# Four graph layers on 16 batches: the order of the first batch's loads, transposes and layer 1 source rows

## What was changed

For batch 0 alone, SyncE stores and spreads the source row of layer 0 ahead of the transposes, and issues both transposes ahead of the weight loads. The adjacency is cast and transposed in halves by source columns j, so the first half holds tiles 0 to 3 whole, and units 0 to 3 wait for it alone. The source rows of layer 1 come from two products with `x1T` into `kp`, ahead of the projection, instead of eight transposes of `st1` behind it. The first section has tables of its own; in them `prepare_rest` stands behind the norm of layer 0, the turn of the self weights between units 6 and 7, the first pair of ramps ahead of the cuts, and GpSimd's load of batch 1's adjacency ahead of the power of the norm. Sections 15, 16 and 17 share one stage; the order in them and in all the other sections is unchanged.

```diff
@@ schedule: the first section gets a stage of its own (for sections 0 to 14 the numbers are the old ones)
-        STAGE = (0, 0, 0, 0, 0, 0, 0, 0, 0, 0, 0, 0, 0, 0, 0, 0, 0, 1, 1)
-        STEPS = 109
+        STAGE = (0, 1, 2, 3, 3, 3, 3, 3, 3, 3, 3, 3, 3, 3, 3, 3, 4)
+        STEPS = 201
@@ the new tables of the first section (entries of -1 left out)
 ON_PE
+    project0=[2, 3, 4], turn0=[0, 1], top0=5, spread0=6, unit0=[7, 8, 9, 10, 11, 12, 13, 15],
+    self_weights=14, turn1=16, sources1=17, project1=18, maxima1=19, spread1=20
 ON_ACT
+    turn0=[0, 1], project0=[2, 3, 4], exps0=5, prepare0=6, unit0=[7, ..., 14], turn1=15, sources1=16,
+    project1=17, exps1=18, ramps_ahead=[19, 24], cut1=[20, 21], cut1_second=[22, 23]
 ON_DVE
+    top0=0, most0=1, maximum0=2, shift0=3, z0=4, unit0=[5, ..., 12], finish0=13, norm0=14, prepare=15,
+    top1=16, maxima1=17, shifts1=18, columns1=[19, 20], cut1=[21, 22], cut1_third=[23, 24]
 ON_POOL
+    adjacency=0, rstd0=1
 ON_SP
+    store_sources=0, sources_ahead=[1, 2, 3]
@@ SyncE
             load_x(0)
+            store_row(0)
+            spread_row(0)
             sp.wait_ge(a_first_half, 16)
-            sp.dma_start_transpose(AT[:, 0, :, 0:HALF], adj_dram[0:HALF, :]).then_inc(at_first_half, 16)
+            sp.dma_start_transpose(AT[:, 0, 0:T // 2, :], adj_dram[:, 0:HALF]).then_inc(at_first_half, 16)
+            sp.wait_ge(a_loaded.sem, a_loaded.of(0))
+            sp.dma_start_transpose(AT[:, 0, T // 2:T, :], adj_dram[:, HALF:N]).then_inc(at_ready.sem, 16)
             load(self_w, L2_gnn_self_w, w1_loaded)
...
-            sp.wait_ge(a_loaded.sem, a_loaded.of(0))
-            sp.dma_start_transpose(AT[:, 0, :, HALF:N], adj_dram[HALF:N, :]).then_inc(at_ready.sem, 16)
...
-                if n is not None and s == at["store_row"]:
+                if n is not None and n > 0 and s == at["store_row"]:
                     store_row(n)
-                if n is not None and s == at["spread_row"]:
+                if n is not None and n > 0 and s == at["spread_row"]:
                     spread_row(n)
@@ GpSimd
-            pool.dma_start(adj_dram[0:HALF, :], first[0:HALF, :]).then_inc(a_first_half, 16)
-            pool.dma_start(adj_dram[HALF:N, :], first[HALF:N, :]).then_inc(a_loaded.sem, 16)
+            pool.dma_start(adj_dram[:, 0:HALF], first[:, 0:HALF]).then_inc(a_first_half, 16)
+            pool.dma_start(adj_dram[:, HALF:N], first[:, HALF:N]).then_inc(a_loaded.sem, 16)
@@ TensorE, layer0_unit
                     if b == 0:
                         pe.wait_ge(at_first_half, 16)
-                    pe.wait_ge(at_ready.sem, at_ready.of(b))
+                    else:
+                        pe.wait_ge(at_ready.sem, at_ready.of(b))
...
+                if b == 0 and jt == T // 2:
+                    pe.wait_ge(at_ready.sem, at_ready.of(b))
@@ TensorE, layer1_sources
+                if b == 0:
+                    pe.wait_ge(weights_ready, 1)
+                    pe.wait_ge(x1T_ready.sem, x1T_ready.of(b))
+                    for n in range(2):
+                        last = pe.matmul(kp[0:H1, n, :], rhs1[:, D:D + H1], x1T[:, n * HALF:(n + 1) * HALF], start=True,
+                                         stop=True)
+                    last.then_inc(s1_made.sem, 1)
+                    return
@@ ScalarE, layer1_sources
-                copy(s1_rows, fp_pair[0:H1, :]).then_inc(s1_copied.sem, 1)
+                copy(s1_rows, (fp_pair if b else kp_pair)[0:H1, :]).then_inc(s1_copied.sem, 1)
@@ VectorE, layer0_unit
-                if jt == 0:
-                    if b == 0:
-                        dve.wait_ge(at_first_half, 16)
+                if jt == 0 and b == 0:
+                    dve.wait_ge(at_first_half, 16)
+                if jt == (T // 2 if b == 0 else 0):
                     dve.wait_ge(at_ready.sem, at_ready.of(b))
```

More of the change, by code:

```diff
@@ L389, in graph_stack @@
         SECTIONS = ((-1,), (0,), (1,), (2,), (3,), (4,), (5,), (6,), (7,), (8,), (9,), (10,), (11,), (12,), (13,),
-                    (14,), (15,), (16,), (17,))
-        STAGE = (0, 0, 0, 0, 0, 0, 0, 0, 0, 0, 0, 0, 0, 0, 0, 0, 0, 1, 1)
-        STEPS = 109
+                    (14,), (15, 16, 17))
+        STAGE = (0, 1, 2, 3, 3, 3, 3, 3, 3, 3, 3, 3, 3, 3, 3, 3, 4)
+        STEPS = 201
         ON_PE = [
+            (dict(maxima1=19, maxima3=-1, project0=[2, 3, 4], project1=18, project2=-1, project3=-1, scores3=[-1, -1,
+                 -1, -1, -1, -1, -1, -1, -1, -1, -1, -1, -1, -1, -1, -1], self2=-1, self_weights=14, shift3=-1,
+                 sources1=17, spread0=6, spread1=20, sum1=[-1, -1, -1, -1, -1, -1, -1, -1], sum2=[-1, -1, -1, -1, -1,
+                 -1, -1, -1], top0=5, turn0=[0, 1], turn1=16, turn2=-1, turn3=-1, turn_back=-1, unit0=[7, 8, 9, 10,
+                 11, 12, 13, 15], unit1=[-1, -1, -1, -1, -1, -1, -1, -1, -1, -1, -1, -1, -1, -1, -1, -1, -1, -1, -1,
+                 -1, -1, -1, -1, -1, -1, -1, -1, -1, -1, -1, -1, -1], values3=[-1, -1, -1, -1, -1, -1, -1, -1, -1, -1,
+                 -1, -1, -1, -1, -1, -1]),),
             (dict(maxima1=93, maxima3=43, project0=[28, 29, 34], project1=91, project2=103, project3=41, scores3=[49,
@@ L400, in graph_stack @@
                  100, 102, 105, 107, 108]),),
[L401 to L407, removed]
+            (dict(maxima1=93, maxima3=43, project0=[28, 29, 34], project1=91, project2=103, project3=41, scores3=[49,
+                 53, 56, 58, 66, 71, 76, 83, 85, 87, 90, 94, 97, 101, 104, 106], self2=0, self_weights=65, shift3=47,
+                 sources1=95, spread0=48, spread1=98, sum1=[19, 24, 25, 26, 35, 36, 37, 38], sum2=[1, 2, 3, 6, 9, 12,
+                 16, 17], top0=44, turn0=[10, 20], turn1=89, turn2=99, turn3=39, turn_back=32, unit0=[73, 74, 75, 78,
+                 79, 80, 81, 82], unit1=[4, 5, 7, 8, 11, 13, 14, 15, 18, 21, 22, 23, 27, 30, 31, 33, 40, 42, 45, 46,
+                 50, 51, 52, 55, 59, 60, 61, 62, 67, 68, 69, 70], values3=[54, 57, 63, 64, 72, 77, 84, 86, 88, 92, 96,
+                 100, 102, 105, 107, 108]),),
@@ new lines, in graph_stack @@
+            (dict(maxima1=93, maxima3=43, project0=[28, 29, 34], project1=91, project2=103, project3=41, scores3=[49,
+                 53, 56, 58, 66, 71, 76, 83, 85, 87, 90, 94, 97, 101, 104, 106], self2=0, self_weights=65, shift3=47,
+                 sources1=95, spread0=48, spread1=98, sum1=[19, 24, 25, 26, 35, 36, 37, 38], sum2=[1, 2, 3, 6, 9, 12,
+                 16, 17], top0=44, turn0=[10, 20], turn1=89, turn2=99, turn3=39, turn_back=32, unit0=[73, 74, 75, 78,
+                 79, 80, 81, 82], unit1=[4, 5, 7, 8, 11, 13, 14, 15, 18, 21, 22, 23, 27, 30, 31, 33, 40, 42, 45, 46,
+                 50, 51, 52, 55, 59, 60, 61, 62, 67, 68, 69, 70], values3=[54, 57, 63, 64, 72, 77, 84, 86, 88, 92, 96,
+                 100, 102, 105, 107, 108]), dict(maxima1=-1, maxima3=121, project0=[-1, -1, -1], project1=-1,
+                 project2=-1, project3=120, scores3=[123, 124, 126, 128, 130, 132, 134, 136, 138, 140, 142, 144, 146,
+                 148, 150, 152], self2=110, self_weights=-1, shift3=122, sources1=-1, spread0=-1, spread1=-1,
+                 sum1=[-1, -1, -1, -1, -1, -1, -1, -1], sum2=[109, 111, 112, 113, 114, 115, 116, 117], top0=-1,
+                 turn0=[-1, -1], turn1=-1, turn2=-1, turn3=119, turn_back=118, unit0=[-1, -1, -1, -1, -1, -1, -1, -1],
+                 unit1=[-1, -1, -1, -1, -1, -1, -1, -1, -1, -1, -1, -1, -1, -1, -1, -1, -1, -1, -1, -1, -1, -1, -1,
+                 -1, -1, -1, -1, -1, -1, -1, -1, -1], values3=[125, 127, 129, 131, 133, 135, 137, 139, 141, 143, 145,
+                 147, 149, 151, 153, 154]), dict(maxima1=-1, maxima3=167, project0=[-1, -1, -1], project1=-1,
+                 project2=-1, project3=166, scores3=[169, 170, 172, 174, 176, 178, 180, 182, 184, 186, 188, 190, 192,
+                 194, 196, 198], self2=156, self_weights=-1, shift3=168, sources1=-1, spread0=-1, spread1=-1,
+                 sum1=[-1, -1, -1, -1, -1, -1, -1, -1], sum2=[155, 157, 158, 159, 160, 161, 162, 163], top0=-1,
+                 turn0=[-1, -1], turn1=-1, turn2=-1, turn3=165, turn_back=164, unit0=[-1, -1, -1, -1, -1, -1, -1, -1],
+                 unit1=[-1, -1, -1, -1, -1, -1, -1, -1, -1, -1, -1, -1, -1, -1, -1, -1, -1, -1, -1, -1, -1, -1, -1,
+                 -1, -1, -1, -1, -1, -1, -1, -1, -1], values3=[171, 173, 175, 177, 179, 181, 183, 185, 187, 189, 191,
+                 193, 195, 197, 199, 200])),
@@ L408, in graph_stack @@
         ]
         ON_ACT = [
+            (dict(cut1=[20, 21], cut1_second=[22, 23], elu=-1, exp3=[-1, -1, -1, -1, -1, -1, -1, -1, -1, -1, -1, -1,
+                 -1, -1, -1, -1, -1, -1, -1, -1, -1, -1, -1, -1, -1, -1, -1, -1, -1, -1, -1, -1], exps0=5, exps1=18,
+                 first2=-1, out3=[-1, -1, -1, -1], prepare0=6, project0=[2, 3, 4], project1=17, project3=-1,
+                 ramps=[-1, -1, -1, -1, -1, -1, -1, -1, -1, -1, -1, -1, -1, -1, -1, -1, -1, -1, -1, -1, -1, -1, -1,
```

(83 more changed lines are left out.)

## What the kernel has to compute

```python
# x (16, 1024, 128) f32, adj (16, 1024, 1024) int32, ones with probability 1/32
# layer 0: one attention head
H = X @ W;  s = H @ a_src;  t = H @ a_dst
e = leaky_relu(s[:, :, None] + t[:, None, :], 0.2)      # e[i, j], source row s over i
att = softmax(e + where(A > 0, 0, -1e9));  x = layernorm(x + relu(att @ H))
# layer 1: eight heads of 16; e_i = h . a_src is the "source row" of a head
e = leaky_relu(e_i[:, None] + e_j[None, :], 0.2) * time_weights; masked softmax; att @ h; elu
x = layernorm(x + layer1(x))
# layer 2: mean over neighbours times a weight, plus a self term, layer norm, relu
# layer 3: four heads of 32, softmax of (Wh . Wh^T)/sqrt(32) under the mask, times Wh
```

## Baseline

| what | value |
|---|---|
| time, median of 3 | 2497.96 us (2496.99 to 2500.25) |
| profiled execution, its time | 2496.31 us |
| its span | 2494.6 us |
| mean granted TensorE clock | 0.967 |
| TensorE busy (matmul) | 2235.6 us, 90% |
| VectorE busy | 2219.4 us, 89% |
| ScalarE busy | 1949.5 us, 78% |
| GpSimd busy | 227.3 us, 9% |

### Its profile

The page is one execution under the profiler, slowest core; times in us unless marked ns, Lnnn a source line. Parts: engine busy times, 40 slices in busy tenths (PEclk is TensorE's granted clock), DMA queues, the critical chain, the costliest instruction groups (busy, mean ns, idle before and its releaser), DMA issues.

```text
span 2494.6 us, 56581 instructions
## 1 busy us (share of the span) xinstructions
PE 2235.6 (90%) x23543; PEld 1514.8 (61%) x23633; DVE 2219.4 (89%) x4184; ACT 1949.5 (78%) x2161; POOL 227.3 (9%) x136
## 2 busy tenths in 40 slices
PE   4668999999999999999999999999999999998956
PEld 3557656585765658576565857566575756657331
DVE  3688899999999999999999999999999999999756
ACT  2758788787978878797987879798787979878614
POOL 0001001010100101010010101001010100101010
PEclk9788999999999999999999999999999999999968
DMA  4526144352614435261543526144352615405030
GB/s 97 128 51 135 37 120 94 86 120 44 127 52 120 94 82 124 43 127 53 120 95 90 115 44 129 51 122 92 94 111 51 126 47 127 87 27 94 9 51 17
DMA packets 260927, 214.20 MB, mean 86 GB/s; under 512 B 137664, under 2 KB 237120, under 8 KB 259648
## 3 DMA queue, kind: packets, MB, share of 16 engines
q0 software_dynamic: 69248, 74.98, 19.6%
q1 hardware_dynamic: 191424, 135.61, 19.0%
HBM read 151.78 MB, written 42.53 MB: 78 GB/s over the span
## 4 chain that ended last, share of the span: by engine, by line
PE 54%; DVE 21%; issue 13%; ACT 9%; DMA 2%; POOL 0%; SPq 0%; POOLq 0%; DVEq 0%; ACTq 0%
PE kp L864 13%; PE kp L847 10%; PE fp L689 8%; DVE weight L1360 8%; PE fp L750 6%; PE kp L840 4%; ACT weight L1080 4%; DMA shared<-shared 2%; PE kp L795 2%; PE kp L731 2%; DVE bstat L1170 2%; PE fp L643 2%; DVE yb L1187 1%; ACT ramp L1037 1%; PE fp L768 1%
## 5 line engine op out<-in xcount | busy, mean ns | idle before, releaser
L1037 ACT ACTIVATE ramp<-s1row,tbig 128x1024 bf16<-128x1024 f32 x864 | 922.1, 1147 | 16.9 <-DVE weight L1360 16.7
L1080 ACT ACTIVATE weight<-kp,shift 128x1024 f32<-128x1024 f32 x512 | 544.8, 1111 | 211.3 <-PE kp L847 206.0
L1360 DVE TENSOR_TENSOR weight<-ramp,AT 128x2048 bf16<-128x2048 bf16 x512 | 609.5, 1218 | 47.1 <-PE fp L750 31.8
L864 PE MATMUL kp<-weight,w 128*33 128x512 f32 x2048 | 488.1, 600 | 12.2 <-DVE weight L1498 5.8
L750 PE MATMUL fp<-vh_parts,weight 128*128 128x102 bf16 x8192 | 428.7, 210 | 40.9 <-DVE weight L1360 30.3
L750 PEld LDWEIGHTS fp<-vh_parts,weight 128*128 128x128 bf16 x8192 | 396.0, 98 | 109.8 <-DVE weight L1360 60.3
L1498 DVE SCALAR_TENSOR_TENSOR weight<-AT,weight 128x1024 f32<-128x1024 bf16 x272 | 321.4, 1218 | 34.5 <-ACT weight L1080 34.1
L847 PE MATMUL kp<-shared 32*128 32x512 f32 x2048 | 295.0, 645 | 24.7 <-ACT weight L1080 21.9
L864 PEld LDWEIGHTS kp<-weight,w 128*33 128x33 f32 x2048 | 100.2, 110 | 334.5 <-issue 232.8
L689 PEld LDWEIGHTS fp<-features,weight 128*128 128x128 f32 x2048 | 233.8, 194 | 44.4 <-issue 42.3
L689 PE MATMUL fp<-features,weight 128*128 128x129 f32 x2048 | 239.3, 278 | 19.8 <-DVE weight L1271 19.1
(11 more groups left out here) (181 smaller groups left out, 2512.8 us busy)
## 6 DMA issues: line engine op xcount, KB each, us to landing
s1row<-s_rows_dram SPq DMA_DIRECT2D x128, 512.0 KB, 4.2
AT<-minus POOLq DMA_DIRECT2D x16, 2048.0 KB, 18.2
adj_bf_dram<-in_adj_dram POOLq DMA_DIRECT2D x15, 2048.0 KB, 12.6
x<-in_x_dram SPq DMA_DIRECT2D x16, 512.0 KB, 4.7
xfT<-s_row_dram SPq DMA_DIRECT2D x16, 512.0 KB, 4.3
shared<-shared SPq DMA_DIRECT2D x32, 256.0 KB, 3.6
out_dram<-elu SPq DMA_DIRECT2D x16, 512.0 KB, 3.2
elu<-x POOLq DMA_DIRECT2D x15, 512.0 KB, 5.3
```

The source lines that it names most:

```text
L864: last = pe.matmul(kp[side(h), 0, :], w3[:, (2 * J + x) * H3 + h, :], weight3[:, w % P_RING, x * HALF:(x + 1) * HALF], start=(J == 0 and x ...
L1037: act.activation(ramp[:, u % R_RING, :], s1row[:, h % S_RING, :], ACT.Relu, bias=tbig1[:, jt, h:h + 1], scale=BIG).then_inc(ramp_ready.sem, 1)
L1080: act.activation(weight3[:, w % P_RING, :], kp[:, 1 + 2 * (w % 2):3 + 2 * (w % 2), :].rearrange("p a n -> p (a n)"), ACT.Exp, bias=shift3[ ...
L1360: dve.tensor_tensor(edges[:, u % B_RING:u % B_RING + 2, :], ramp[:, u % R_RING:u % R_RING + 2, :], AT[:, third, jt:jt + 2, :], ALU.min).th ...
```

## Timing with the edit

The edit hardly moved the run time (-0.45%).

The kernel after takes 2487.05 us (median of 6, 2481.54 to 2489.98) against 2496.69 us for the kernel before, measured beside it (2495.55 to 2500.25). The ratio is 0.9955, 95% interval 0.9945 to 0.9965: about 0.45% faster. The profiled execution took 2489.98 us, the slowest of the six, with a span of 2488.3 us and a mean granted TensorE clock of 0.968.

A forecast was written before the change was run, and what follows sets the result against it. The prediction took the kernel, where the change acts, as bound only by its start, the lone batch awaiting its data; -11.5 + 1.1 + 0.5 = -9.9 us took 2498 to 2488 us, range 2484 to 2494.

The forecast's parts named there:

- 0.5 us net for layer 1's source rows: Layer 1, batch 0: source product ahead of the projection costs 1.5 us, of which about 1 us comes back.
- The first unit's start: Batch 0, layer 0: first masked unit at about 28.4 us, 11.5 us earlier, with the first transpose as last wait.
- the row's store lands after 2.2 us as before: Batch 0 start: source row's store leaves at about 17.7 us and the spread follows 2.2 us later, at 19.9.
- a slower cast: Column-half cast: 2 to 3 us slower stays in range; cast and transposes each twice as long give about 2499 us.
- The exposed preparation: Layer 1 preparation, about 4.1 us of VectorE after the norm against 3.1 us of transposes and copy: 1.1 us exposed.
- The source rows by two products: Layer 1, batch 0: the source product ahead of the projection takes an estimated 1.5 us, at most 3.3.
- the bound: Upper limit for layer 1's source product: 3.3 us, from the projection's 1152 columns in 3.68 us.
- The early load for batch 1: First section: loading batch 1's adjacency earlier adds nothing, as its own load was not waited for.
- All later stages only shift: Stages after the start-up: they only move earlier, since no batch depends on absolute time.

## Review

### Why the prediction was right, and where its terms were off

The prediction said 2488 us from three terms: the first unit 11.5 us earlier, 1.1 us of exposed weight preparation, and 0.5 us net for layer 1's source rows. The kernel after took 2487.05 us: a gain of 9.6 us where 9.9 was forecast. The mechanism was right, and the total fits better than its terms, which is in part luck: the first unit came 1.6 to 2.6 us later than forecast, 0.4 to 1.2 us that the sum had at nothing came back in the units, and some of the gain is left without an account.

**Main cause.** The gain is the source row's new place in SyncE's queue. Before, the row was ready at 17.65 us, its store was issued at 30.99, and the first masked unit started at 39.90; after, the store went out at 17.63 and the first unit started at 31.02. With the row put back behind the transposes and the loads, the second transpose back behind the first weight loads, and everything else of the change kept, the kernel took 2499.8 us, 12.8 us more than with it and 0.1% slower than the kernel before. The column halves are the second part: with the adjacency cast and transposed in halves by rows again and the row still first, it took 2492.0 us, so of the 9.6 us about half needs both. The row's new place without the rest of the change was not tried.

**The first unit's start.** The prediction had 28.4 us, 11.5 us earlier than before; the profile has 31.02, 8.9 us earlier (30.0 and 30.2 in the profiles of two kernels that differ from it only behind the norm). The mechanism was right: the last wait is on the first transpose. The term was mis-sized, in its step that the row's store lands after 2.2 us as before. It took 3.75 us (3.0 and 3.2 in those two), beside a cast by half rows of 2080 packets for 2.10 MB instead of 96, with a median landing after 13.3 us instead of 9.7. With the cast in whole rows, the only difference in the program up to there, the store took 1.85 us. That is 1.5 of the 2.6 us; most of the rest is the first transpose, which took 9.2 us to land where the forecast had about 8, 0.4 more than the longer one before. The prediction named a slower cast as its risk, but priced it as a later adjacency and not as a slower store of the row, and that is where it acted.

**The exposed preparation.** Forecast 1.1 us. `x1T`, the turned x1, was complete at 63.00 us and the first product started at 64.15: 1.15 us, as forecast. When the turns of x1 were made 0.87 us faster by keeping TensorE busy, the products still waited for VectorE, 3.07 us instead of 2.20, which shows that VectorE's work ends last. What the old place of this work had cost was left out of the sum: from the first masked unit to the turn of x1 the kernel before took 28.3 us, and four profiles without it between the units, and without the wait for weights told below, took 27.1 to 27.9. By those, 0.4 to 1.2 us came back there.

**The source rows by two products.** Forecast 1.5 us, with 3.3 as the bound; they took 3.58 us, over the bound. The granted clock was 0.50, the lower level of 1.2 GHz, after TensorE had idled 9.58 us for the norm and 2.20 us for the preparation; ten added products of the same 512 columns took 0.88 us each at a granted clock of 1.00, against 1.79 here. The bound was taken from a projection (71.40 to 75.08 us) that ran partly at the upper level, as the windows of the kernel before show, from 73 to 75 us (the granted clock is the third number from the end):

```profile
73.00:74.00 1.00, 1.00 (x6) 1.00 (x6) 0.00 (x0) 0.00 (x0) 0.00 (x0) 0.50 1.07 229
74.00:75.00 1.00, 1.00 (x7) 0.86 (x6) 0.00 (x0) 0.00 (x0) 0.00 (x0) 0.78 0.00 0
```

Yet the net was as forecast: with the products and early ramps undone, the way from the turn of x1 to the first head's sum took 31.0 us against 31.3, so the pair costs 0.4 us. One return was not foreseen: behind the products the projection (67.66 to 70.03) ran almost wholly at 1.00 and took 2.37 us instead of 3.68; the window of the kernel after:

```profile
68.00:70.00 2.00, 2.00 (x16) 1.81 (x15) 0.00 (x0) 0.78 (x1) 0.00 (x0) 1.00 0.11 16
```

**The early load for batch 1.** The prediction said that it adds nothing. In the profiled execution it may have taken something: the cast of batch 1 was issued at 35.31 us, right after the last weight load of the first group at 35.19 (23.61 before, as the change also moves these loads behind both transposes), and TensorE then stood 0.78 us, until 48.28, for these weights. The DMA view of 32 to 50 us in the kernel after (size, median from issue to landing) shows the loads that shared the time with this cast:

```profile
adj_bf_dram<-in_adj_dram POOLq DMA_DIRECT2D x1, 2048.0 KB, 15.9
...
weight<-in_L_gnn_self_w_dram SPq DMA_DIRECT2D x1, 64.0 KB, 2.4
...
rhs<-n_L_gnn_rel_weights_dram SPq DMA_DIRECT2D x1, 64.0 KB, 12.8
```

A load of 64 KB ahead of it landed in 2.4 us and one just behind it in 12.8. In the profiles of the two kernels that share the program up to the norm, the last such weight load was issued 0.1 to 0.2 us ahead of the cast as here, the two loads of its kind landed after 4.2 to 4.4 us in the median instead of 7.8, and TensorE did not wait. With row halves they took 8.2, but TensorE came to these weights only at 49.34 us and did not wait either. So the load was late in two of four profiles and cost time in one. By the Trainium skill, DMA: Bandwidth & Descriptors, section "Queues, rings and completion order", each DMA engine alternates between its queues packet by packet; that the small load lands long after its issue while packets of this cast are large (2.10 MB in some 80) agrees with it, though no run here shows the order of the packets. The cast's part in the delay is read from these landings and was not tried by itself.

**All later stages only shift.** Nearly. The profiled pair keeps 6.37 us at the first head, falls to 2.8 us where batch 1's source rows are stored (193.34 to 190.54), and has 6.3 at the last output. Between 124 and 190 us, where it lost, the granted clock was lower; the windows of before, then of after, from 124 to 190 us:

```profile
124.00:190.00 66.00, 40.56 (x454) 38.59 (x451) 54.14 (x100) 36.29 (x42) 3.86 (x3) 0.80 0.23 57
```

```profile
124.00:190.00 66.00, 40.29 (x376) 37.29 (x373) 53.07 (x101) 32.82 (x37) 3.82 (x3) 0.75 0.23 57
```

That the clock cost these microseconds is not shown, and such dips did not decide the outcome: the two fastest kernels had 0.68 and 0.69 in the same window. What goes with the times is when the first head of layer 1 was summed, in one profile of each kernel against the median time:

| kernel | first head, us | earlier than before | gain in time |
|---|---|---|---|
| before | 97.68 | | |
| row halves, row first | 92.88 | 4.8 | 4.6 |
| row and second transpose late | 102.09 | -4.4 | -3.2 |
| after, source rows of layer 1 turned as before | 88.46 | 9.2 | 10.9 |
| after, ten products added | 89.39 | 8.3 | 11.3 |
| after | 91.31 | 6.4 | 9.6 |

The start orders the times roughly, and leaves up to 3 us open. For the kernel after, the profiled execution was a slow sample of its start: it took 6.3 us less than the profiled one of the kernel before (2489.98 against 2496.31), as its own lead says, and the median gained 9.6. What the other two kernels gained beyond their lead, 1.7 and 3.0 us, is not explained.

### What to carry to other kernels

In a start-up where one batch is alone, list for the first unit every input with its place in the issuing engine's queue; here a 4 KB store stood 13.3 us, from 17.65 to 30.99, behind two transposes and eight loads with its data ready. When a transfer is cut so that its first half suffices, look at the packets that the cut makes: here half rows turned 96 packets into 2080 and slowed the small store that was now the critical one. Price a TensorE step behind an idle stretch at the clock that the profile grants there, not at the mean of its line.

### What the runs showed of the hardware that was not expected

- The cast of 2.10 MB went as 96 packets by whole rows and as 2080 by half rows; the median landing rose from 9.7 to 13.3 us, and a 4 KB store issued meanwhile released the spread behind it after 3.0 to 3.75 us in three profiles instead of 1.85 in one.
- A 64 KB load issued 0.35 us after a 2 MB cast landed after 12.8 us; one issued 2.3 us ahead of the cast, after 2.4 us.
- With ten added products of 512 columns ahead of the norm the granted clock was 1.00 from 54 to 60 us; TensorE ended its turns at 59.03 and idled 3.07 us, and the clock was 0.50 from 60 to 64 us all the same, and the two products took 3.58 us, to the hundredth what they took without the added work.
